# Layer-norm statistics made inside the feed-forward, and mask tables made behind the normalization

## The diff under test

The statistics of the first two groups (eight tiles), with their roots and shifts, are made at the end of `ffn0`, behind the output of the tile before the last; `normalize_all` takes them over (`begun`, `moments`) and starts with the third group. The moments lie in a spare part of the weight stage. For the second attention, `prepare` runs after the first group's low halves and no longer before them. `dve_mask` moves from `measure` to the start of VectorE's part of the attention proper. `ffn0` clears its semaphores at its end, which it did not do before.

```diff
 def normalize_all(...
-        mean_var = s.sb("mean_var", [P, NT, 2])
-        rstd = s.sb("rstd", [P, NT])
-        shift = s.sb("shift", [P, NT])
+        mean_var, rstd, shift = moments or (s.sb("mean_var", [P, NT, 2]), s.sb("rstd", [P, NT]), s.sb("shift", [P, NT]))
...
-            for i in range(NT // G):
-                pool.wait_ge(s_aggr, G * i + G)
+            for i in range(begun, NT // G):
+                n = i - begun
+                pool.wait_ge(s_aggr, G * n + G)
...
             def statistics(i):
+                if i < begun:
+                    return
...
-                if i == 0 and prepare:
+                if i == 0 and prepare and not begun:
                     prepare(dve)
                 low(i)
+                if i == 0 and prepare and begun:
+                    prepare(dve)
...
             def center(i):
-                act.wait_ge(s_shift, i + 1)
+                if i >= begun:
+                    act.wait_ge(s_shift, i - begun + 1)
...
 def attention(...
             dve_mat_tops(dve, 0)
-            if not rms:
-                dve_mask(dve)
...
         @block.vector
         def _(dve):
             prime(dve, "dve")
+            if not rms:
+                dve_mask(dve)
...
 def ffn0(...
+        next_mean_var, next_rstd, next_shift = moments
+        next_stats = s.sb("next_stats", [P, 4 * BEGUN, 6])
...
+        s.zero_semaphores()
...
             output(NT - 1)
+            dve.wait_ge(s_x, NT)
+            for t in range(4 * BEGUN):
+                nc.vector.bn_stats(next_stats[:, t, :], g.x[:, t, :]).then_inc(s_next_stats, 1)
+                if t:
+                    dve.wait_ge(s_next_stats, t)
+                    nc.vector.bn_aggr(next_mean_var[:, t - 1, :], next_stats[:, t - 1, :]).then_inc(s_next_aggr, 1)
+            dve.wait_ge(s_next_stats, 4 * BEGUN)
+            nc.vector.bn_aggr(next_mean_var[:, 4 * BEGUN - 1, :], next_stats[:, 4 * BEGUN - 1, :]).then_inc(s_next_aggr, 1)
             output(NT)
...
+            for i in range(BEGUN):
+                pool.wait_ge(s_next_aggr, 4 * i + 4)
...
+                nc.gpsimd.tensor_tensor(group, group, g.minus_half[:, 0:4], ALU.pow).then_inc(s_next_rstd, 1)
...
 def program(...
+            spare = stage[:, layout(1)[3][4] * 512:]
+            moments = (spare[:, 0:2 * NT].rearrange("p (t n) -> p t n", n=2), spare[:, 2 * NT:3 * NT],
+                       spare[:, 3 * NT:4 * NT])
...
```

More of the change, by code:

```diff
@@ L183, in normalize_all @@
 def normalize_all(nc, g, xT, stage, prefetch=None, measure=None, arrived=None, prepare=None, weights_high=None,
-                  weights_low=None):
+                  weights_low=None, begun=0, moments=None):
     G = 4
@@ L212, in _ @@
         def _(pool):
-            for i in range(NT // G):
-                pool.wait_ge(s_aggr, G * i + G)
+            for i in range(begun, NT // G):
+                n = i - begun
+                pool.wait_ge(s_aggr, G * n + G)
                 group = rstd[:, G * i:G * i + G]
                 nc.gpsimd.tensor_scalar(group, mean_var[:, G * i:G * i + G, 1], EPS, None, ALU.add).then_inc(s_var, 1)
-                pool.wait_ge(s_var, i + 1)
+                pool.wait_ge(s_var, n + 1)
                 nc.gpsimd.tensor_tensor(group, group, g.minus_half[:, 0:G], ALU.pow).then_inc(s_rstd, 1)
-                pool.wait_ge(s_rstd, i + 1)
+                pool.wait_ge(s_rstd, n + 1)
                 away = shift[:, G * i:G * i + G]
                 nc.gpsimd.tensor_tensor(away, mean_var[:, G * i:G * i + G, 0], group, ALU.mult).then_inc(s_product, 1)
-                pool.wait_ge(s_product, i + 1)
+                pool.wait_ge(s_product, n + 1)
                 nc.gpsimd.tensor_scalar(away, away, -1.0, None, ALU.mult).then_inc(s_shift, 1)
@@ L232, in statistics @@
                 for t in range(G * i, G * i + G):
-                    if t >= G:
-                        dve.wait_ge(s_aggr, t - G + 1)
+                    n = t - G * begun
+                    if n >= G:
+                        dve.wait_ge(s_aggr, n - G + 1)
                     nc.vector.bn_stats(stats[:, t % G, :], g.x[:, t, :]).then_inc(s_stats, 1)
                     if t % G:
-                        dve.wait_ge(s_stats, t)
+                        dve.wait_ge(s_stats, n)
                         nc.vector.bn_aggr(mean_var[:, t - 1, :], stats[:, (t - 1) % G, :]).then_inc(s_aggr, 1)
-                dve.wait_ge(s_stats, G * i + G)
+                dve.wait_ge(s_stats, G * (i - begun) + G)
                 nc.vector.bn_aggr(mean_var[:, G * i + G - 1, :], stats[:, G - 1, :]).then_inc(s_aggr, 1)
@@ L293, in _ @@
                 for t in range(G * i, G * i + G):
-                    if t == G * i:
-                        act.wait_ge(s_shift, i + 1)
+                    if t == G * i and i >= begun:
+                        act.wait_ge(s_shift, i - begun + 1)
                     act.wait_ge(s_turned, t + 1)
@@ L325, in load_weights, with attention @@
                      wo.rearrange("(h p) n -> p h n", p=P)[:, ds(group * HG, HG), :]).then_inc(s_stage, 16)
-def attention(nc, io, g, layer, xT, stage, s_stage, x_arrived=None, last_load=None, tail=None):
+def attention(nc, io, g, layer, xT, stage, s_stage, x_arrived=None, last_load=None, tail=None, begun=0, moments=None):
     rms = layer == 0
@@ L521, in low @@
                 split_lo(dve, 0, 0, n, n + 1)
-        normalize_all(nc, g, xT, f"l{layer}n", prefetch, measure, x_arrived, prepare, high, low)
+        normalize_all(nc, g, xT, f"l{layer}n", prefetch, measure, x_arrived, prepare, high, low, begun, moments)
         if rms:
@@ L1444, in load_piece, with ffn0 @@
                  src[:, (n % 4) * rows:(n % 4 + 1) * rows, :]).then_inc(loaded, 16)
-def ffn0(nc, io, g, early, s_load, stage, s_stage):
+BEGUN = 2
+def ffn0(nc, io, g, early, s_load, stage, s_stage, moments):
     with Scope(nc, "f0") as s:
@@ L1600, in ffn0 @@
         s_passed = s.sem("passed")
+        next_mean_var, next_rstd, next_shift = moments
+        next_stats = s.sb("next_stats", [P, 4 * BEGUN, 6])
+        s_next_stats, s_next_aggr, s_next_var, s_next_rstd, s_next_product, s_next_shift = (
+            s.sem(n) for n in ("next_stats", "next_aggr", "next_var", "next_rstd", "next_product", "next_shift"))
+        s.zero_semaphores()
         block = s.enter_context(nc.Block())
@@ L1757, in _ @@
             output(NT - 1)
+            dve.wait_ge(s_x, NT)
[6 more added lines that the diff above has]
+            nc.vector.bn_aggr(next_mean_var[:, 4 * BEGUN - 1, :], next_stats[:, 4 * BEGUN - 1, :]).then_inc(s_next_aggr, 1)
             output(NT)
             dve.wait_ge(s_x, NT + 1)
+            dve.wait_ge(s_next_aggr, 4 * BEGUN)
         @block.gpsimd
@@ L1806, in _ @@
             step(NT - 1, ahead=False, further=False)
+            for i in range(BEGUN):
+                pool.wait_ge(s_next_aggr, 4 * i + 4)
+                group, away = next_rstd[:, 4 * i:4 * i + 4], next_shift[:, 4 * i:4 * i + 4]
+                nc.gpsimd.tensor_scalar(group, next_mean_var[:, 4 * i:4 * i + 4, 1], EPS, None, ALU.add).then_inc(s_next_var, 1)
+                pool.wait_ge(s_next_var, i + 1)
+                nc.gpsimd.tensor_tensor(group, group, g.minus_half[:, 0:4], ALU.pow).then_inc(s_next_rstd, 1)
+                pool.wait_ge(s_next_rstd, i + 1)
+                nc.gpsimd.tensor_tensor(away, next_mean_var[:, 4 * i:4 * i + 4, 0], group, ALU.mult).then_inc(s_next_product, 1)
+                pool.wait_ge(s_next_product, i + 1)
+                nc.gpsimd.tensor_scalar(away, away, -1.0, None, ALU.mult).then_inc(s_next_shift, 1)
+            pool.wait_ge(s_next_shift, BEGUN)
         @block.scalar
@@ L2384, in program @@
                 attention(nc, io, g, 0, xT, stage, s_stage[0], x_arrived, last_load)
-                ffn0(nc, io, g, early, s_load, stage, s_stage[1])
+                ffn0(nc, io, g, early, s_load, stage, s_stage[1], moments)
             with Scope(nc, "f1t") as q:
@@ L2389, in program @@
                 with Scope(nc, "l1") as r:
-                    attention(nc, io, g, 1, r.sb("xT", [P, 2, KD, T], F16), stage, s_stage[1], tail=table)
+                    attention(nc, io, g, 1, r.sb("xT", [P, 2, KD, T], F16), stage, s_stage[1], tail=table, begun=BEGUN,
+                              moments=moments)
                 ffn1(nc, io, g, table)
```

## What the kernel has to compute

```python
x = x + _L0_xattn_ref(_layernorm(x), ctx_1024, Wq, Wk, Wv, Wo, gq, gk)
x = x + _L0_ffn_ref(_layernorm(x), gate_w, gate_b, val_w, val_b, out_w, out_b)   # quantized, SiLU gate
x = x + _L1_xattn_ref(_layernorm(x), ctx_1024, mask, Wq, Wk, Wv, Wo)             # masked softmax
x = x + _L1_ffn_ref(_layernorm(x), lut, gate_idx, up_idx, down_idx)

def _layernorm(x, eps=1e-05):
    m = jnp.mean(x, axis=-1, keepdims=True)
    v = jnp.var(x, axis=-1, keepdims=True)
    return (x - m) / jnp.sqrt(v + eps)

# in _L1_xattn_ref
scores = jnp.where(mask, scores, -jnp.inf)
attn = jnp.nan_to_num(jax.nn.softmax(scores, axis=-1), nan=0.0)
```

## The kernel as it stood

| what | value |
|---|---|
| median of 3 runs | 2258.14 us (2256.45 to 2260.02) |
| the profiled execution's own time | 2259.4 us |
| its span | 2258.1 us |
| mean granted TensorE clock | 0.962 of full speed |
| busy share of the span: TensorE, VectorE, ScalarE, GpSimd | 89%, 68%, 50%, 34% |
| second attention's normalization, first statistics to last low half | 1094.05 to 1133.10 us |
| VectorE busy in 1100 to 1110 us, 1110 to 1120 us | 9.93 of 10 us, 9.72 of 10 us |
| TensorE busy in the same two stretches | 3.52 us, 3.45 us |

### Profiler output for the unedited kernel

One profiled execution on the slowest core, in us unless ns is written; L12 is line 12 of the kernel. 1 busy time (PEld: TensorE's weight loads), 2 busy tenths in 40 slices (PEclk: granted clock), 3 DMA queues, 4 the chain that ended last, 5 costly groups with the idle time before them and its releaser, 6 DMA issues. The chain is left out here.

```text
span 2258.1 us, 46055 instructions
## 1 busy us (share of the span) xinstructions
PE 2010.5 (89%) x11878; PEld 1160.2 (51%) x11878; DVE 1539.5 (68%) x3514; ACT 1133.9 (50%) x2345; POOL 764.2 (34%) x1398
## 2 busy tenths in 40 slices
PE   2799999999999943999589999999999898999999
PEld 1455555555555521444356666666666553444444
DVE  7687788778877767999768777677666886221221
ACT  4566555655655546777544444435444578211211
POOL 1465555645555532655223333323333010000000
PEclk9899999999999976999689999999999999999999
DMA  4434433433344362000033432432423441000000
GB/s 172 98 75 85 103 74 65 107 84 75 70 85 112 65 205 89 0 0 0 10 85 62 103 53 57 106 52 56 85 57 60 110 123 54 1 19 19 0 19 19
DMA packets 367979, 153.01 MB, mean 68 GB/s; under 512 B 341824, under 2 KB 343872, under 8 KB 366336
## 3 DMA queue, kind: packets, MB, share of 16 engines
q1 hardware_dynamic: 367728, 151.73, 29.6%
q10 hardware_dynamic: 144, 0.00, 0.0%
HBM read 63.58 MB, written 4.21 MB: 30 GB/s over the span
## 5 line engine op out<-in xcount | busy, mean ns | idle before, releaser
L761 ACT ACTIVATE l0x_probs<-l0x_score,l0x_bias,l0x_gain_q 128x256 f32<-128x256 f32 x256 | 142.2, 565 | 215.5 <-DVE l0x_bias L898 214.9
L761 ACT ACTIVATE l1x_probs<-l1x_masked,l1x_bias 128x256 f32<-128x256 f32 x256 | 127.9, 500 | 159.6 <-DVE l1x_halves L933 88.6
L75 PE MATMUL l1x_proj<-l_xT,l1x_W 128*128 (+1 forms) x1536 | 182.3, 275 | 3.9 <-DVEq L1198 2.8
L75 PE MATMUL l0x_proj<-l0x_W,all_cT 128*128 (+1 forms) x768 | 178.4, 382 | 2.8 <-DVEq L1198 2.8
L75 PE MATMUL l0x_out<-l0x_W,l0x_oT 128*128 (+1 forms) x768 | 177.5, 381 | 0.0
L1100 POOL TENSOR_SCALAR l1x_recip_up<-l1x_recip,l1x_mask_now 128x2 f32<-128x2 f32 x128 | 45.9, 358 | 387.7 <-DVE l1x_recip L914 295.6
L75 PE MATMUL l1x_out<-l1x_W,l1x_oT 128*128 (+1 forms) x768 | 172.0, 381 | 0.0
L75 PEld LDWEIGHTS l1x_proj<-l_xT,l1x_W 128*128 (+1 forms) x1536 | 151.3, 99 | 38.4 <-issue 6.0
L75 PE MATMUL l0x_proj<-l0x_W,l_xT 128*128 (+1 forms) x768 | 171.0, 379 | 0.0
L933 DVE SCALAR_TENSOR_TENSOR l0x_halves<-l0x_probs,l0x_recip_up,l0x_halves 128x256 f16<-128x256 f32 x256 | 112.9, 482 | 52.0 <-POOL l0x_halves L1105 49.4
L933 DVE SCALAR_TENSOR_TENSOR l1x_halves<-l1x_probs,l1x_recip_up,l1x_halves 128x256 f16<-128x256 f32 x256 | 115.8, 493 | 35.6 <-POOL l1x_halves L1105 35.5
(11 more groups left out here) (249 smaller groups left out, 4419.0 us busy)
## 6 DMA issues: line engine op xcount, KB each, us to landing
mid_stage<-in_gu_idxT SPq DMA_DIRECT2D x32, 344.0 KB, 4.8
mid_stage<-in_wq SPq DMA_DIRECT2D x8, 1024.0 KB, 5.5
mid_stage<-in_wo SPq DMA_DIRECT2D x8, 1024.0 KB, 8.5
mid_stage<-in_down_idxT SPq DMA_DIRECT2D x42, 128.0 KB, 2.6
all_x<-in_x SPq DMA_DIRECT2D x4, 1024.0 KB, 14.8
f0w_late<-in_out_wT SPq DMA_DIRECT2D x4, 1024.0 KB, 11.1
out_x<-all_x SPq DMA_DIRECT2D x16, 256.0 KB, 2.0
mid_stage<-in_gate_wT SPq DMA_DIRECT2D x3, 1024.0 KB, 5.1
```

The lines of the kernel that those rows point to most:

```text
L75: mm = pe.matmul(out, lhs(a, k), rhs(b, k), start=first and n == 0, stop=last and n == len(passes) - 1)
L761: ins = nc.scalar.activation(probs[:, h % 2, qt, :], src, ACT.Exp, bias=bias[:, h, qt:qt + 1], scale=gain_q[:, qt, h:h + 1] if rms else -1 ...
```

## Forecast, written ahead of the run

VectorE was taken to set the pace in the second attention's normalization: 5.45 + 3.52 = 8.97 us, plus 1 to 2 us from ScalarE, less 0.5 us, about 10 us less. Expected 2248 us, between 2243.5 and 2254.

## Measured

Run time stayed within half a per cent, down by 0.42%.

| | before | changed |
|---|---|---|
| median time | 2258.14 us | 2249.01 us |
| range of 7 runs | 2256.28 to 2261.08 us | 2245.98 to 2253.17 us |
| ratio to before, 95% interval | | 0.9958 [0.9949, 0.9967] |
| span of the profiled execution | 2258.1 us | 2251.1 us |
| last output row of the feed-forward, its start on VectorE | 1092.68 us | 1096.27 us |

The kernel is faster by 9.13 us at the median, and the interval of the ratio leaves 7.5 to 11.5 us (0.0033 and 0.0051 of 2258.14 us). In the stretch that the change touches the two traces differ by 10.48 us. The two single spans differ by 7.0 us only, because the profiled execution of the changed kernel reached this stretch 3.59 us later.

The account below looks back on a forecast made before the run.

Parts of the forecast that it names:

- 5.45 us of statistics: Second attention's normalization start: eight tiles' statistics on VectorE, moved into the feed-forward's 9.60 us wait for TensorE, save 5.45 us.
- 3.52 us of mask tables: Normalization, behind the weight maxima: mask tables on VectorE, moved to the start of the attention proper, should save 3.52 us.
- 1 to 2 us for ScalarE running further ahead: Normalization's last two groups: first tiles at once and earlier transposes put ScalarE further ahead of VectorE, gaining about 1 to 2 us.
- 0.5 us for clearing semaphores: End of the feed-forward: clearing some forty semaphores, and one more round of waits, allowed 0.5 us of cost.
- the other engines stood waiting for these statistics: Start of the second attention's normalization: the other engines wait for VectorE's eight tiles of statistics, 5.45 us.
- The mask tables cost nothing in the attention proper: Start of the attention proper: VectorE's 4.60 us wait before the queries' first low half should take the 3.52 us of tables.
- the tables' first reader: Attention proper: the first reader of the mask tables was said to run only at 1146.95 us.
- The danger that was named: Attention proper, way to no gain: mask tables delay the first weight splits, and with them the projections, by 3.52 us.
- lose 3 us at a lower clock: Attention start, way to no gain: TensorE stays at the lower clock for longer and loses 3 us.
- every engine would be held for some 2 us: End of the feed-forward, way to no gain: the semaphore clearing holds every engine for some 2 us.

## Review

### Why the prediction was right, and where its account was short

**The main cause.** In the second attention's normalization VectorE is the engine that sets the pace, and the change takes work out of its chain: from the feed-forward's last output row to the first projection the kernel needed 41.85 us, and needs 31.37 us. With the eight tiles' statistics made a second time in the normalization, ScalarE's early start kept, 5.56 us came back; with the mask tables put back, 3.49 us; with the new order of the weight factors alone in the kernel before, 1.32 us were gained. The kernels that were run also give two ways from the kernel before to the changed one. With the new order first, then the statistics, then the tables, the steps are 1.32, 5.67 and 3.49 us; with the tables first, then the statistics, then the new order, they are 0.92, 5.51 and 4.05 us. Both come to 10.48 us, as they must. The statistics are worth nearly the same on either way, while the tables and the order depend on each other.

**The sum.** The prediction counted 5.45 us of statistics and 3.52 us of mask tables as leaving the chain, 1 to 2 us for ScalarE running further ahead, less 0.5 us for clearing semaphores: about 10 us, 2248 us. Measured: 2249.01 us, 9.13 us less (7.5 to 11.5 us by the interval), and 10.48 us in the stretch itself.

**The statistics are free at their new place.** It was said that 5.45 us fit into the 9.60 us in which VectorE waits for the feed-forward's last product. They took that wait down to 3.71 us, and the block behind it began as soon as before (0.63 and 0.62 us behind the last output row). Right. That the other engines stood waiting for these statistics was not what cost: with ScalarE free to start at once and the statistics made again, 5.56 of the 10.48 us were gone.

**The mask tables cost nothing in the attention proper.** The wait of 4.60 us in front of the first low half of the queries fell to 1.19 us, and the first masked score comes 12.34 us behind the first projection (12.42 us before). Right in the outcome, but one row was misread: the tables' first reader was said to run at 1146.95 us, which is the first masked score. GpSimd's copy of the tables comes first, at 1134.95 us in the kernel before; in the changed kernel it waited for the tables until 1131.96 us, and there was room for it. The danger that was named, a delay of VectorE's weight splits by the whole 3.52 us, did come about, as the first split behind the normalization began 0.42 us behind the first projection before and 3.94 us behind it with the change, but no projection or score came later for it. Nor did TensorE lose 3 us at a lower clock: its first 24 matmuls of the attention took 5.21 us before and 5.12 us with the change, with 0.50 of full speed (1.2 GHz) granted over their first 4 us in both.

**The mask tables' 3.52 us as a gain of their own: the step that was wrong.** The prediction added them up because VectorE has no gap there. But behind the tables stood the weight factors, which need the maxima back from memory, and that trip took 5.4 us (from 1105.87 us, when VectorE had made them, to about 1111.25 us). From the trace of the kernel before, the two transfers (KB each, median us from issue to landing):

```profile
l1x_all_tops<-tops SPq DMA_DIRECT2D x1, 256.0 KB, 3.9
tops<-l1x_mat_tops SPq DMA_DIRECT2D x1, 2.0 KB, 1.4
```

The tables were filling that trip. With the tables moved and nothing else, the kernel gained 0.92 us in the stretch and nothing that can be measured in its time (ratio 0.9999 [0.9985, 1.0012]), as VectorE then waited 2.49 us for the maxima. What makes the sum hold is the new place of the factors: the first group's low halves now run while the maxima travel. With the factors put back ahead of them, the change gained 6.43 us and not 10.48 us, and 2.38 us of the difference lie in one new wait for the transfer. The prediction saw in the new order only an earlier start of ScalarE's work; its larger part, about 2.4 of 4.05 us, is this wait. The page "DMA: Bandwidth & Descriptors" of the Trainium skill has it among its "Rules for kernel authors": issue a transfer early, compute meanwhile, and wait for it late. The traces agree: 2.38 us of waiting with the factors first, none in the changed kernel with the low halves first. That the sum came out is in part luck, then: the 3.52 us were there to be had only through the new order, which the prediction valued for something else. And the trip is covered with almost nothing to spare. In the changed kernel the maxima were back at about 1109.1 us (the read was issued at 1105.49 us and took 3.6 us), and VectorE reads them at 1109.12 us; with the statistics made a second time the read took 4.1 us, and VectorE waited 0.50 us for it, though the low halves came first.

**VectorE "never stands still", and ScalarE's 1 to 2 us.** The first was nearly so: in the last two groups of tiles VectorE waited for ScalarE four times, 1.7 us in all before, 0.3 us with the change. This is the part that the new order brings back by its own: 1.32 us alone, where 1 to 2 us were predicted. Of the two reasons given for it only the order counts. ScalarE's earlier first tiles are not enough: with the factors put back ahead of the first low halves it started as early as in the changed kernel, and the four waits of 1.7 us were there again.

**The clearing of some forty semaphores.** 0.5 us were allowed, and the stretch shows no such cost: VectorE began the next block 0.63 us behind the last output row (0.62 us before) and ScalarE 0.66 us behind it. It was feared that every engine would be held for some 2 us; only SyncE was, whose first transfer came 2.34 us later (below).

**What stays open.** The three kernels with one part undone had medians 1.9 to 3.2 us above the changed kernel, where their stretches are 3.5 to 5.6 us longer. Intervals of 4 to 7 us hold both, and they were not timed together with the full change, so that each part's worth is shown in the trace of the stretch and not in the time of the whole kernel. Open too is whether the change costs something ahead of the stretch: all four traced kernels with the statistics in the feed-forward were at a lower granted clock in 106 to 109 us, in the first attention, and reached the stretch at 1093.25 to 1096.27 us, and none of the three with the feed-forward as before (1091.15 to 1092.68 us). There is one trace of each.

### What to carry to other kernels

Work of a pacing engine that seems free to remove may be covering a transfer's trip; look for the next instruction that needs that transfer, and see how long the trip is, before its time is counted as a gain. Where two parts of a change hide each other's waits, their worth doesn't add: here the mask tables were worth 0.9 us alone and 3.5 us behind the new order. A pacing engine's work goes well into a wait of its own in the block before, as long as the wait is longer than the work: here 5.45 us of work went into 9.60 us, and 3.71 us of waiting were left.

### What the runs showed of the hardware

A 2 KB write to memory and its read back as a 256 KB broadcast took 1.4 and 3.6 to 4.1 us, from issue to landing, in the seven traces; the greater part is the read. In the three traces in which VectorE stood waiting for them, the maxima were used 5.1 to 5.6 us after they had been made.

The clearing at the end of the feed-forward, which is all that the change adds to SyncE's work there, shows on SyncE alone. Its first transfer of the normalization, before and after the change:

```profile
1093.92 0.34 SPq L361 DMA_DIRECT2D l1x_mask<-in_mask  x1
```

```profile
1099.85 0.34 SPq L366 DMA_DIRECT2D l1x_mask<-in_mask  x1
1104.07 0.34 SPq L423 DMA_DIRECT2D tops<-l1x_mat_tops  x1
1105.49 0.32 SPq L428 DMA_DIRECT2D l1x_all_tops<-tops  x1
```

Counted from the end of the last output row, it was issued at 0.49 us before (1093.43 to 1093.92 us) and is issued at 2.83 us with the change (1097.02 to 1099.85 us), 2.34 us later, while VectorE starts at the same distance as before. The other five traces divide the same way: 0.48 to 0.49 us without the clearing, 2.83 us with it. The mask is not needed for another 28 us and the next transfer waits for the maxima until 1104.07 us, so nothing came of it.
